# Picking each batch's expert matrix by a gather, with the first batch's loads inside the preparation

**Profiler page.** One profiled execution on the slowest core, in us unless ns is written; L12 is line 12 of the kernel. 1 busy time (PEld: TensorE's weight loads), 2 busy tenths in 40 slices (PEclk: granted clock), 3 DMA queues, 4 the chain that ended last, 5 costly groups with the idle time before them and its releaser, 6 DMA issues.

```text
span 4861.2 us, 70568 instructions
## 1 busy us (share of the span) xinstructions
PE 4253.7 (88%) x25568; PEld 3038.8 (63%) x25808; DVE 2612.4 (54%) x5783; ACT 2489.6 (51%) x4700; POOL 1272.4 (26%) x637
## 2 busy tenths in 40 slices
PE   6996688898989898888989898888989898988887
PEld 3441466676767666666767676666767676666665
DVE  8991545545463646455454646455454636455553
ACT  0002464737474555647374655647374746546472
POOL 0000132231414232231414142332314142322313
PEclk9995899999999999999999999999999999999999
DMA  3223653636364554536364644536363645545361
GB/s 120 105 97 67 200 172 106 192 109 183 124 195 132 162 164 118 178 105 193 115 182 136 188 144 138 169 107 191 109 183 124 195 132 162 163 113 182 108 181 48
DMA packets 534759, 704.31 MB, mean 145 GB/s; under 512 B 45280, under 2 KB 254992, under 8 KB 534384
## 3 DMA queue, kind: packets, MB, share of 16 engines
q1 hardware_dynamic: 517520, 666.23, 46.2%
q10 hardware_dynamic: 16896, 33.56, 1.8%
HBM read 529.30 MB, written 35.72 MB: 116 GB/s over the span
## 4 chain that ended last, share of the span: by engine, by line
PE 54%; DVE 12%; SPq 7%; ACT 6%; issue 5%; DMA 3%; POOL 3%; another core or an unknown queue 0%; POOLq 0%; DVEq 0%; ACTq 0%
PE bank L846 33%; SPq L536 7%; PE bank L891 5%; PE bank L927 5%; PE bank L915 3%; PE bank L950 3%; DVE prob L1118 2%; PE bank L916 2%; DMA stack<-parts 2%; DVE parts L1197 1%; ACT probT L719 1%; DMA V<-in_L_cond_W 1%; DVE parts L1103 1%; ACT prob L698 1%; PE bank L855 1%
## 5 line engine op out<-in xcount | busy, mean ns | idle before, releaser
L628 POOL TENSOR_TENSOR w<-w_raw,w 128x1024 fp32r<-128x1024 f32 x240 | 587.7, 2449 | 2067.0 <-ACT w L689 1935.7
L698 ACT ACTIVATE prob<-prob,low 128x512 f32<-128x512 f32 x1024 | 736.6, 719 | 171.8 <-DVE low L1118 171.8
L1197 DVE TENSOR_TENSOR parts<-gel,parts 128x512 fp32r<-128x512 f32 x256 | 261.3, 1021 | 893.7 <-ACT parts L814 893.7
L719 ACT ACTIVATE probT<-bank 128x512 f32<-128x512 f32 x1024 | 608.8, 595 | 248.7 <-PE bank L927 234.0
L927 PE MATMUL bank<-ident,prob 128*128 128x128 f32 x4096 | 641.1, 280 | 96.3 <-ACT probT L719 70.4
L1118 DVE CUSTOM_DVE_ANT_0 prob<-bank,prob 128x512 f32<-128x512 f32 x1024 | 696.3, 680 | 0.0
L927 PEld LDWEIGHTS bank<-ident,prob 128*128 128x128 f32 x4096 | 504.2, 145 | 204.3 <-issue 77.8
L915 PE MATMUL bank<-stack 128*128 128x512 f32 x1024 | 485.5, 476 | 105.0 <-DMA stack<-parts 58.2
L1117 DVE COPY fence<-cur 128x1 f32<-128x1 f32 x1024 | 155.5, 152 | 676.8 <-PE bank L916 334.9
L846 PE MATMUL bank<-xT,stack 128*128 128x512 f32 x1920 | 491.5, 405 | 23.1 <-DVE xT L1089 12.0
L628 POOL TENSOR_TENSOR stack<-V,stack 128x1024 fp32r<-128x1024 f32 x144 | 353.0, 2454 | 596.2 <-ACT stack L689 592.5
(11 more groups left out here) (182 smaller groups left out, 5881.9 us busy)
## 6 DMA issues: line engine op xcount, KB each, us to landing
prob<-in_fside_Bx16xSxS SPq DMA_DIRECT2D x512, 512.0 KB, 4.9
stack<-parts SPq DMA_DIRECT2D x1024, 128.0 KB, 2.5
V<-in_L_cond_W SPq DMA_DIRECT2D x256, 256.0 KB, 3.7
w_raw<-in_L_cond_W SPq DMA_DIRECT2D x256, 256.0 KB, 3.0
field<-in_x SPq DMA_DIRECT2D x16, 1024.0 KB, 5.3
x<-total ACTq DMA_DIRECT2D x16, 1024.0 KB, 5.9
xin<-x SPq DMA_DIRECT2D x16, 1024.0 KB, 5.6
w_raw<-in_L_cond_Wv SPq DMA_DIRECT2D x64, 256.0 KB, 2.9
```

The costliest lines, as they stand in the source:

```text
L628: pool.tensor_tensor(w[s][:, 1, :], w_raw[s], w[s][:, 0, :].bitcast(F32), ALU.subtract).then_inc(w_lo[s], 1)
L698: act.activation(prob[:, i, :], prob[:, i, :], ACT.Exp, bias=low[:, i:i + 1], scale=-1.0, accum_out=total[:, g % 2, i:i + 1]).then_inc(exp ...
L719: act.activation(probT[:, i % 8, :], turned[e % 2][:], ACT.Copy).then_inc(turned_copied[e % 2], 1)
L1197: v.tensor_tensor(parts[:, 2 * (f % 2) + 1, :], gel[:, f % 2, :], parts[:, 2 * (f % 2), :].bitcast(F32), ALU.subtract).then_inc(g_lo, 1)
```

**Timings so far.**

| | before |
|---|---|
| median of 3 runs | 4866.53 us (4855.59 to 4870.71) |
| the profiled execution: its own time, its span | 4863.62 us, 4861.2 us |
| TensorE busy | 4253.7 us, 88% |
| VectorE busy | 2612.4 us, 54% |
| ScalarE busy | 2489.6 us, 51% |
| GpSimd busy | 1272.4 us, 26% |
| mean granted clock of TensorE | 0.945 |

**Task.**

```python
def _L1(src, timestep, W_ada, b_ada, ...):            # B, S, D = 16, 512, 512
    emb = silu(_sin_emb(timestep)) @ W_ada + b_ada    # [16, 1024]
    scale, shift = split(emb[:, None, :], 2, axis=-1)
    x = _ln(src) * (1.0 + scale) + shift
    ...                                               # attention, feed-forward

def _L2(hidden_states, domain_id, down_W, up_W, expert_W, ...):   # A, E = 128, 16
    hidden = gelu(einsum('bsd,ad->bsa', hidden_states, down_W) + down_b)
    idx = clip(domain_id, 0, E - 1)
    expert_out = einsum('bsa,boa->bso', hidden, expert_W[idx]) + expert_b[idx][:, None, :]
    hidden = where(valid, expert_out, hidden) + domain_emb[idx][:, None, :]
    hidden = einsum('bsa,da->bsd', hidden, up_W) + up_b
    ...                                               # residual, layer norm
```

**Change tried.** The adapter's three matrix inputs come with their last two axes swapped. The one-hot products, the store, the reload, the turning and the second store are gone; in their place GpSimd gathers 128 rows per batch entry out of the swapped expert matrices, by row numbers worked out in the preparation. The adapter matrices are loaded as they lie. The preparation now runs with the tiles of the layers block in place, uses two of them as its room, and holds the first entry's loads (input, mask, first weights, constants) and its layer-norm statistics. The rows of scale and shift, the second QK weights and the bias of the first entry are still loaded in the layers block.

```diff
 def prepare(...):
             def _(sp):
+                sp.dma_start(keep["ident"][:], identity).then_inc(keep["ident_in"], 16)
+                for dst, src in (ti, fr, turn (two), idi, ln):          # the six small ones
+                    sp.dma_start(dst, src).then_inc(angles_in, 16)
+                sp.dma_start(w_ada, W_ada.rearrange("(k p) n -> p k n", p=P)).then_inc(loads, 16)
+                early["sync"](sp)
+                for dst, src in ((bada, b_ada.partition_broadcast(B)), (vecs[:, 0, :], expert_b), (vecs[:, 1, :], emb),
+                                 (dw, down_T.rearrange("(k p) a -> p k a", p=P)), (keep["up_T"][:], up_T)):
                     sp.dma_start(dst, src).then_inc(loads, 16)
-                sp.wait_ge(at, PICKS)
-                sp.dma_start(sel_rows, ewo[:]).then_inc(st, 16)
-                sp.wait_ge(st, 16)
-                sp.dma_start(selb[:], sel_rows.rearrange("b (o a) -> o b a", a=A)).then_inc(sel_in, 16)
-                sp.wait_ge(at, PICKS + 4)
-                sp.dma_start(sel_turned.rearrange("b a o -> a b o"), selt[:]).then_inc(st, 16)
-                sp.wait_ge(steps, 1000)
-                sp.dma_start(ada_rows, ada[:]).then_inc(st, 16)
-                sp.wait_ge(st, 16 * 3)
+                sp.wait_ge(ada_ready, 1)
+                sp.dma_start(ada_rows, ada).then_inc(st, 16)
+                sp.wait_ge(st, 16)
             def _(v):
...
+                link(v.tensor_scalar(idf[:], idf[:], float(A), ln[:, 0:1], ALU.mult, ALU.add))
+                link(v.tensor_copy(keep["expert_row"][:], idf[:]))
...
+                v.tensor_copy(embT, bank[3][:, 0:KB * B].rearrange("p (k b) -> p k b", b=B)).then_inc(embT_ready, 1)
+                early["vector"](link, v)
+                v.wait_ge(loads, 16 * 6)
+                v.wait_ge(ada_full, 2)
...
             def _(t):
-                for m in range(PICKS):
-                    if m >= 4:
-                        t.wait_ge(at, m - 3)
-                    t.matmul(picked[m % 4][0:B, :], hot[0:E, :], ew[:, m * 512:(m + 1) * 512], start=True, stop=True).then_inc(pe, 1)
...
-                for q in range(4):
-                    t.wait_ge(at, PICKS + q - 1)
-                    for j in range(4):
-                        mm = t.transpose(bank[q % 2][:, j * A:j * A + A], selb[:, 4 * q + j, :], ident[:])
-                    mm.then_inc(pe, 1)

 def layers(...):
+        def early_loads(sp):
...
+            load_x(sp, 0)
+            load_mask(sp, 0)
+            load_first_weights(sp, 0)
...
+        def early_statistics(link, v):
+            number_mask(v, 0)
+            v.wait_ge(x_in, 16)
+            for q in range(TB):
+                variance(v, link, xin, q)
+
+        prepare_with((probT, prob), bank, {"sync": early_loads, "vector": early_statistics})
...
-                load_input(0, 0)
-                load_first_weights(0)
-                for n, src, wd in (...):                                # seven column constants, five row constants
-                    sp.dma_start(...).then_inc(consts_in, 16)
+                load_ada(0)
+                load_second_qk(sp, 0)
...
-                    sp.wait_ge(mixed, b + START)
-                    sp.dma_start(sel_T[:], sel_turned[b:b + 1].rearrange("o a c -> a (o c)")).then_inc(sel_in, 16)
...
             def _(pool):
+                    pool.wait_ge(mixed, b + START)
+                    pool.indirect_dma_start(sel_T[:], None, expert_T.rearrange("e a o -> (e a) o"),
+                                            bass.IndirectOffsetOnAxis(ap=keep["expert_row"][:, b:b + 1], axis=0)).then_inc(sel_in, 16)
                     split_lo(0, ITEMS[0] * b + W0_QK + 2)
```

More of the change, by code:

```diff
@@ L240, in quarter_turn, with prepare @@
         link(v.tensor_scalar(t, t, 3.1415925, -3.1415925, ALU.min, ALU.max))
-def prepare(nc, keep, step_id, domain, theta, phi, W_ada, b_ada, down_W, up_W, expert_W, expert_b, emb,
-            freqs, lane, identity, ada_rows, sel_rows, sel_turned):
-    ident = keep["ident"]
+def prepare(nc, keep, room, bank, early, step_id, domain, theta, phi, W_ada, b_ada, down_T, up_T, expert_b, emb,
+            freqs, lane, identity, ada_rows):
+    wide_room, rows_room = room
     with ExitStack() as ctx:
@@ L250, in prepare @@
         sem = lambda name: ctx.enter_context(nc.semaphore(name))
-        bank = [ctx.enter_context(nc.psum_tensor(f"prep_bank{i}", [P, 512], F32)) for i in range(8)]
-        picked = bank[4:8]
+        w_ada = wide_room[:, 0:2 * KB, :].rearrange("p (k h) c -> p k (h c)", h=2)
+        rows = lambda n, count=1: rows_room[0:n[0], n[1]:n[1] + count, :].rearrange("p t c -> p (t c)")
+        bada, ada = rows((B, 0), 2), rows((B, 2), 2)
+        ang, kk, emb_rows = rows((B, 4)), rows((B, 5)), rows((B, 6))
+        dw = rows((P, 7)).rearrange("p (k a) -> p k a", a=A)
+        vecs = rows((E, 8))[:, 0:2 * A].rearrange("p (v a) -> p v a", a=A)
+        fr = rows((B, 9))[:, 0:D // 2]
+        embT = rows((P, 10))[:, 0:KB * B].rearrange("p (k b) -> p k b", b=B)
         tt = sb("time", [B, 4])
         ti = sb("time_i", [B, 1], I32)
[L255 to L260, removed]
         idi, idf = sb("idi", [P, B], I32), sb("idf", [P, B])
@@ L269, in prepare @@
         turn2, tk = sb("turn2", [P, 2, B]), sb("tk", [P, 2, B])
[L270 to L274, removed]
+        angles_in, loads, steps, st = (sem(f"prep_{n}") for n in ("angles_in", "loads", "steps", "st"))
+        turned_in, emb_turned, ada_full, picked = (sem(f"prep_{n}") for n in ("turned_in", "emb_turned", "ada_full", "picked"))
+        emb_ready, embT_ready, ada_ready, angles_ready, sines_ready, hot_ready = (
+            sem(f"prep_{n}") for n in ("emb_ready", "embT_ready", "ada_ready", "angles_ready", "sines_ready", "hot_ready"))
         scal = keep["scal"]
-        PICKS = A * A // 512
         with nc.Block() as block:
@@ L281, in _ @@
             def _(sp):
-                sp.dma_start(ident[:], identity).then_inc(keep["ident_in"], 16)
-                for dst, src in ((idi[:], domain.partition_broadcast(P)), (ln[:], lane), (ew[:], expert_W.rearrange("e o a -> e (o a)"))):
-                    sp.dma_start(dst, src).then_inc(ew_in, 16)
+                sp.dma_start(keep["ident"][:], identity).then_inc(keep["ident_in"], 16)
                 for dst, src in (
                     (ti[:], step_id.rearrange("(b o) -> b o", o=1)),
[L287 to L290, removed]
+                    (fr, freqs.partition_broadcast(B)),
                     (turn[:, 0, :], theta.partition_broadcast(P)), (turn[:, 1, :], phi.partition_broadcast(P)),
-                    (dw[:], down_W), (uw[:], up_W.rearrange("(k p) a -> p k a", p=P)),
+                    (idi[:], domain.partition_broadcast(P)), (ln[:], lane),
                 ):
+                    sp.dma_start(dst, src).then_inc(angles_in, 16)
[3 more added lines that the diff above has]
+                                 (dw, down_T.rearrange("(k p) a -> p k a", p=P)), (keep["up_T"][:], up_T)):
                     sp.dma_start(dst, src).then_inc(loads, 16)
-                sp.wait_ge(at, PICKS)
-                sp.dma_start(sel_rows, ewo[:]).then_inc(st, 16)
+                sp.wait_ge(ada_ready, 1)
+                sp.dma_start(ada_rows, ada).then_inc(st, 16)
                 sp.wait_ge(st, 16)
-                sp.dma_start(selb[:], sel_rows.rearrange("b (o a) -> o b a", a=A)).then_inc(sel_in, 16)
-                sp.wait_ge(at, PICKS + 4)
-                sp.dma_start(sel_turned.rearrange("b a o -> a b o"), selt[:]).then_inc(st, 16)
-                sp.wait_ge(steps, 1000)
-                sp.dma_start(ada_rows, ada[:]).then_inc(st, 16)
-                sp.wait_ge(st, 16 * 3)
             @block.vector
@@ L308, in _ @@
                 link = Link(v, steps)
[L309 to L319, removed]
+                link.mark(v.memset(scal[:], 0.0))
+                v.wait_ge(angles_in, 16 * 6)
                 link(v.tensor_scalar(tt[:, 0:1], ti[:], 1.0, None, ALU.mult))
@@ L338, in _ @@
-                v.sem_inc(keep["prep_emb"], 1)
-                v.wait_ge(keep["prep_ada"], 3)
+                v.sem_inc(angles_ready, 1)
+                link(v.tensor_scalar(idf[:], idi[:], 1.0, None, ALU.mult))
+                link.mark(v.tensor_scalar(ge[:], idf[:], 0.0, None, ALU.is_ge))
+                link(v.tensor_scalar(lt[:], idf[:], float(E), None, ALU.is_lt))
+                link(v.tensor_tensor(ge[:], ge[:], lt[:], ALU.mult))
+                link.mark(v.tensor_copy(scal[:, :, 0], ge[:]))
@@ new lines, in _ @@
+                link.mark(v.tensor_scalar(scal[:, :, 1], ge[:], -1.0, 1.0, ALU.mult, ALU.add))
+                link(v.tensor_scalar(idf[:], idf[:], 0.0, float(E - 1), ALU.max, ALU.min))
+                v.tensor_scalar(hot[:], idf[:], ln[:, 0:1], None, ALU.is_equal).then_inc(hot_ready, 1)
+                link(v.tensor_scalar(idf[:], idf[:], float(A), ln[:, 0:1], ALU.mult, ALU.add))
+                link(v.tensor_copy(keep["expert_row"][:], idf[:]))
```

(161 more changed lines are left out.)

58 lines of the change are left out of this document (17 added, 41 removed).

**Forecast.** The prediction took a serial prologue, with bandwidth and engines mostly idle, as the bound where the change acts. Its terms put the first turn at 451 instead of 517.69 us, 67 us earlier: 4866.5 - 67 = 4800 us, range 4784 to 4818.

**Outcome.** Change in run time: -1.7%.

| | before | after |
|---|---|---|
| median of the runs | 4861.06 us (4854.94 to 4870.71, 4 runs) | 4780.22 us (4773.05 to 4790.74, 4 runs) |
| ratio, 95% interval | | 0.9834 (0.9805 to 0.9863) |
| the profiled execution: its own time, its span | 4863.62 us, 4861.2 us | 4773.05 us, 4771.2 us |
| TensorE busy | 4253.7 us | 4186.0 us |
| GpSimd busy | 1272.4 us | 1289.7 us |

The kernel became 80.8 us faster by the medians; the interval of the ratio allows 67 to 95 us. The forecast was 4800 us with a range from 4784 us: the direction and the place were right, the gain was larger than the range allowed. The forecast counted down from 4866.5 us, the median of three runs; a fourth run brought the median of before to 4861.06 us.

What follows compares the result with a forecast made beforehand.

Steps and rivals of the forecast that it cites:

- the one-hot products and the chain behind them: Serial prologue: 64 product records, 54.9 us busy, then store, reload and 16 turns; the change removes all of that.
- The second half of the change: Layers block: the mask's 7.66 us and the statistics, 498.37 to 503.79, leave the path; preparation loads grow to roughly 6.7 MB.
- the starting point of the sum: Preparation: its loads run from about 388 to 402 us; the grown loads were counted from there to 415.
- start of the preparation's loads: Preparation: loads begin at about 388 us.
- loads that the W_ada product waits for: Preparation: roughly 6.7 MB, 20 us at 340 GB/s, taken as 27 us with small packets, ending at 415.
- W_ada product: Preparation, after its loads: the product stays on the path and takes 9.8 us.
- VectorE, store of ada_rows, leaving the block: End of the preparation: about 3 us on VectorE, 5.1 us store, 2 us to leave the block, ending at 435.
- rows of scale and shift: Layers block, before the first turn: the two rows of ada remain on the path, 7 us.
- adapting the input: Layers block, before the first turn: took 13.9 us beside GpSimd, about 9 us after the change.
- The bias loads: Layers block, behind the first turn: they have landed by the time they are needed.
- the turns and products behind the first turn: Layers block: they stay as they are.
- the strongest way to end slower: Batches: issuing a 128-row gather holds GpSimd, delaying weight splits; 5 us lost in each of 16 gives 4880 us; slower: 0.04.

**Why the forecast found the cause and fell short of the size.**

The main cause of the 80.8 us is that the one-hot products and the chain behind them left a serial preparation. The forecast said this, and the runs bear it out. With the first entry's loads and statistics where they had been, and the rest of the change kept, the kernel took 4773.1 us against 4865.1 of before in the same comparison, and the stretch from the preparation's first issue to the first turn of the input was 80.5 us shorter (58.8 against 139.2 us). Of that, 62.7 us lie ahead of the W_ada product: where the products' 54.9 us and a 10.1 us wait for ScalarE had stood; 17.2 us lie between that product and the layers block, where the store, reload, turning and second store of the picked matrices had been. Halving the products in the kernel before took 28.1 us off that stretch, about half of 54.9.

Not all of the 62.7 us is the products'. In the kernel before VectorE began the sine embedding, which the W_ada product needs, 21.0 us after the first issue, when the last of ten loads behind the 1 MB of expert matrices had landed; with the change it began 5.6 us after it, since six small loads now have a wait of their own and the expert matrices are no longer loaded there. With the products gone and the loads as before, the W_ada product would have started about 33 us after the first issue instead of 18.0 (an estimate: before, the embedding was combined at 409.87 us, and with the loads put back the product started 1.8 us after this step). So about 15 us of the gain belong to those waits for loads, and no run measured them alone. A remainder stays open too: the gain of that kernel is 83 to 99 us, and the stretch gives 80.5.

**The second half of the change was worth nothing as built, and the forecast counted it as a gain.** It let the mask's wait and the statistics leave the path of the layers block, which they did: 11.5 us by the runs with and without it. It also let the preparation's loads grow, to 27 us, but did not set the two against each other. With the first entry's loads ahead of the five last ones that the W_ada product waits for, that product started 11.4 us later. With the five put first and nothing else changed, the stretch was 11.9 us shorter (the kernel took 4772.3 us, range 4766 to 4780, against 4780.2, range 4773 to 4791).

**The step that failed is the starting point of the sum.** The forecast placed the preparation's loads "from about 388 to 402 us". The first of them is issued at 378.45 us in the kernel before and at 377.69 after. It counted from the traffic behind a gap, and left out a slice at 378 to 383 us, 236 GB/s and 1.1 MB, that belongs to the preparation: it is the 1 MB of expert matrices. The kernel before, 375 to 410 us in 40 slices of 0.875 us, and the issue of that load:

```profile
GB/s 393 377 255 0 0 78 606 599 0 0 0 0 0 0 0 0 22 118 178 407 421 403 412 398 279 166 272 51 0 0 0 0 0 0 0 0 0 0 0 9
```

```profile
379.79 0.43 SPq L284 DMA_DIRECT2D ew<-in_L_cond_expert_W  x1
```

The field step's stores end by 377.6 us, 1.1 MB moved between 379.4 and 382, nothing until 389, and then 2.7 MB with W_ada among them. Why nothing moved for 7 us is open. Term by term, forecast against trace of the changed kernel, which meet the first turn at 451 and at 437.4 us:

| term | forecast, us | trace, us |
|---|---|---|
| start of the preparation's loads | 388 | 377.7 |
| loads that the W_ada product waits for | 27 | 29.4 |
| W_ada product | 9.8 | 9.6 |
| VectorE, store of ada_rows, leaving the block | 10 | 4.2 |
| rows of scale and shift | 7 | 4.1 |
| adapting the input | 9 | 12.4 |

The start alone is 10.3 us of the 13.6 us by which the forecast was late. The rest partly cancels. The loads' term, 27 against 29.4 us, came near by luck. It was worked out from 6.7 MB and a bandwidth; in the trace the W_ada product waited for the last of 33 issues, 24.5 us after the first, and its landing 4.8 us later, and with its own five loads issued first it started 17.9 us after the first issue with the same bytes in the queue and no load to wait for.

Two terms were taken at durations that belonged to a busier queue: the store of ada_rows took 5.1 us beside a 1 MB store and 1.9 alone, and a row of shift 7.1 us beside the input and the mask and 3.6 without them. One term was too small: the adapting was thought to be mostly free of GpSimd and was not. Its first two products with scale and shift took 2.71 us each while GpSimd split weights, and 0.69 us where those splits were held back, which brought the first turn 4.8 us closer. In the words of the Trainium skill (SBUF — State Buffer, section "SBUF: two separate sides"), VectorE and GpSimd share one port pair, which "is an **exclusive lock**, not a bandwidth split". By that rule a VectorE pass with two inputs in SBUF waits for the whole of a GpSimd instruction that reads SBUF and started first. The trace agrees: 2.71 us is far more than twice 0.69, and each of the two long passes ended 0.5 us after one of the two splits of 2.5 and 2.8 us beside them.

**What was right.** The bias loads did not hold the first scores, the turns and products behind the first turn kept their lengths (3.65 us for the turns in both, 265.3 us before and 265.9 after from the first turn to the first adapter product), and the gather on GpSimd, named as the strongest way to end slower, cost nothing that the runs show: GpSimd's issue of one takes 1.0 to 1.7 us in each of 16 entries, and with a plain load in its place the kernel took 4783.5 us, against 4780.2 with it.

**The range was too narrow at its lower end** (4784 us; measured, 4780.2). It rested on the spread of the runs of before and left no room for a misread start, though no row of the issues themselves had been taken for it. Of the 19.8 us by which the time itself was missed, 5.5 come from the time that it counted down from, 4866.5 us by three runs and 4861.1 by four. Traced executions of kernels whose batches run the same code differed by up to 10.4 us over 15 entries, so the difference of 90 us between the two profiled executions need not all be the change's: 79.5 us lie ahead of the first turn, and 10.8 in the batches, about the size of this spread.

**What to carry to other kernels.**

Time a serial stretch from the issue row of its first transfer to the first instruction that it lets go, and not from slices of traffic, since traffic in a slice can belong to either side of a boundary. When loads are moved into an earlier wait, queue them behind everything that the wait itself needs; here the order alone was worth 11.9 us of the stretch, and without it moving them gained nothing there. Give the small loads at the head of a chain a wait of their own, so that it need not wait for the large ones; here that is worth about 15 us by an estimate, and was not measured alone. A duration taken from a trace belongs to the company that the instruction had there: for a small transfer and for a VectorE pass beside GpSimd ask what runs beside it after the change.

**What the runs showed of the hardware that was not expected.**

Issuing is not always short. In the changed kernel SyncE took 6.09 us for four loads of 256 KB and 2.61 us for one column of 512 numbers, where others took 0.43 us, and the last of its 33 loads was issued 24.5 us after the first. Timeline of its queue, as it fell behind:

```profile
385.50 6.09 SPq L468 DMA_DIRECT2D w_raw<-in_L_cond_Wv  x4
391.64 0.43 SPq L512 DMA_DIRECT2D bq_col<-in_L_cond_bq  x1
...
394.23 2.61 SPq L512 DMA_DIRECT2D g_col<-in_L_cond_g  x1
...
402.22 0.51 SPq L289 DMA_DIRECT2D up_T<-in_L_cond_up_W  x1
```

That last load landed 4.8 us later and released the W_ada product. Whether the long issues came from a full queue was not tried.

TensorE's granted clock was 0.50, the level of 1.2 GHz, through the one-hot products from 400 to 460 us; between 420 and 440 us the engine was busy for 20.00 of 20 us at that level. It had been idle for 23.9 us before the first of them. In the layers block it reached 1.00, the level of 2.4 GHz, between 540 and 560 us. Windows of the kernel before (busy us and instructions of each engine, clock, DMA share, GB/s):

```profile
420.00:440.00 20.00, 20.00 (x24) 3.36 (x23) 0.00 (x0) 6.94 (x12) 0.00 (x0) 0.50 0.00 0
...
540.00:560.00 20.00, 15.40 (x72) 10.19 (x72) 11.14 (x33) 12.71 (x29) 7.42 (x3) 1.00 0.44 116
```

The product records of 16 x 16 weights and 512 columns took 1054 ns there; the layers block's records of 128 x 128 weights and the same 512 columns took 396 ns on average.
